# One-hots of an attention sweep made by ScalarE, with turn and gates of a norm behind a block's last group

**Trace summary.** One profiled execution on the slowest core, in us unless ns is written; L12 is line 12 of the kernel. 1 busy time (PEld: TensorE's weight loads), 2 busy tenths in 40 slices (PEclk: granted clock), 3 DMA queues, 4 the chain that ended last, 5 costly groups with the idle time before them and its releaser, 6 DMA issues. The chain is left out here.

```text
span 2948.1 us, 49522 instructions
## 1 busy us (share of the span) xinstructions
PE 2269.8 (77%) x9771; PEld 1564.2 (53%) x9772; DVE 1646.5 (56%) x4332; ACT 412.8 (14%) x1024; POOL 1395.2 (47%) x1470
## 2 busy tenths in 40 slices
PE   5947788998678887777778996776666676765897
PEld 3625556666566665556555663444444444444444
DVE  6786345663344543455556906733566666665455
ACT  0010011121011110111112323321000000001222
POOL 0031577774777776765552002414777665440000
PEclk9978889999788999898898998987887777665888
DMA  1022555554555556554343001003555433230000
GB/s 51 0 79 89 163 162 164 169 170 147 161 164 167 171 165 188 160 144 120 109 114 73 0 18 34 22 9 78 130 128 128 115 99 94 80 78 5 13 16 16
DMA packets 144598, 294.14 MB, mean 100 GB/s; under 512 B 40880, under 2 KB 84804, under 8 KB 144310
## 3 DMA queue, kind: packets, MB, share of 16 engines
q0 software_dynamic: 76416, 230.02, 28.6%
q1 hardware_dynamic: 52572, 44.32, 4.9%
q10 hardware_dynamic: 15572, 19.38, 2.1%
HBM read 269.47 MB, written 24.16 MB: 100 GB/s over the span
## 5 line engine op out<-in xcount | busy, mean ns | idle before, releaser
L620 POOL DMA_INDIRECT ring<-tab,idxc x900 | 865.2, 961 | 351.2 <-issue 317.7
L873 DVE TENSOR_SCALAR oh<-iota,boff,dstf 128x125 bf16<-128x125 f32 x1116 | 339.5, 362 | 427.5 <-PE PS L1600 371.4
L641 POOL DMA_INDIRECT ring<-gtab,idx x392 | 408.4, 1042 | 288.2 <-issue 116.1
L1598 PE MATMUL PS<-ring,oh 128*125 x1116 | 366.6, 328 | 202.8 <-DVE oh L873 107.0
L1600 PE MATMUL PS<-ring,oh 128*125 x2232 | 487.9, 307 | 0.0
L1847 PE MATMUL PS<-bigq,oh 128*125 x976 | 365.4, 538 | 99.9 <-DVE oh L1148 99.8
L1598 PEld LDWEIGHTS PS<-ring,oh 128*125 128x125 bf16 x1116 | 161.5, 145 | 326.0 <-issue 258.2
L1847 PEld LDWEIGHTS PS<-bigq,oh 128*125 128x125 f32 x976 | 244.6, 263 | 162.2 <-issue 111.0
L1600 PEld LDWEIGHTS PS<-ring,oh 128*125 128x125 bf16 x2232 | 313.2, 146 | 11.3 <-issue 6.9
L1532 PE MATMUL PS<-ring 128*125 128x512 bf16 (+1 forms) x812 | 172.6, 365 | 61.8 <-DVE ring L782 60.5
L629 POOL TENSOR_TENSOR bigv<-bigv 125x512 f32<-125x512 f32 x25 | 35.6, 1424 | 293.6 <-DVE bigv L1052 293.6
(11 more groups left out here) (399 smaller groups left out, 3219.9 us busy)
## 6 DMA issues: line engine op xcount, KB each, us to landing
ring<-tab,idxc POOLq DMA_INDIRECT x900
bigq<-drow SPq DMA_DIRECT2D x98, 125.0 KB
tab<-scratch ACTq DMA_DIRECT2D x50, 187.5 KB
wB<-adj SPq DMA_DIRECT2D x25, 305.2 KB
ring<-gtab,idx POOLq DMA_INDIRECT x392
scratch<-in_x_dram ACTq DMA_DIRECT2D x25, 125.0 KB
gtab<-bigv SPq DMA_DIRECT2D x25, 125.0 KB
st<-gtab ACTq DMA_DIRECT2D x25, 125.0 KB
```

What stands on the lines that cost most here:

```text
L620: pool.indirect_dma_start(out=Gs[:, t, 0:3 * D], out_offset=None, in_=tab[L][:, :], in_offset=bass.IndirectOffsetOnAxis(ap=idxc[:, t:t + 1 ...
L641: pool.indirect_dma_start(out=G[:, t % SLOTS, :], out_offset=None, in_=gtab[:, :], in_offset=bass.IndirectOffsetOnAxis(ap=idx[:, t:t + 1], ...
L873: dve.tensor_scalar(ohb[:, u, :], iota[:, :], boff[:, ds(b, 1)], dstf[:, ds((q + base) % NG * U + u, 1)], ALU.add, ALU.is_equal).then_inc( ...
L1598: pe.matmul(S, ohb[:, u, :], row(2 * D, 3 * D + 1), start=first and u == 0, stop=False, skip_group_check=True)
```

**Timings so far.**

| what | value |
|---|---|
| time, median of 3 | 2945.95 us (2941.65 to 2946.58) |
| the profiled execution's own time | 2949.82 us |
| its span in the trace | 2948.1 us |
| attention sweep, first to last of its edge matmuls | 2032.3 to 2698.8 us |
| in 2032 to 2700 us: TensorE, VectorE, ScalarE, GpSimd busy | 460.8, 430.2, 26.0, 397.7 us |
| granted TensorE clock, 2100 to 2200 us and 2600 to 2700 us | 0.83 and 0.65 |
| gathers (GpSimd) issued in 2100 to 2200 us and 2600 to 2700 us | 75 to 76 and 20 |
| groups multiplied in the same stretches | 21 and 16 |

**Reference program.**

```python
h = (x @ W).reshape(n, HEADS, HID)              # 4 heads of 64
a_src = jnp.einsum('nhf,hf->nh', h, att_src)
a_dst = jnp.einsum('nhf,hf->nh', h, att_dst)
e = jax.nn.leaky_relu(a_src[src] + a_dst[dst], 0.2)   # self loops included
m = jax.ops.segment_max(e, dst, num_segments=n)
num = jnp.exp(e - m[dst])
denom = jax.ops.segment_sum(num, dst, num_segments=n)
msg = (num / denom[dst])[:, :, None] * h[src]
out = jax.ops.segment_sum(msg, dst, num_segments=n)
return jax.nn.relu(out.reshape(n, 256) + bias)
```

**Change tried.** The one-hots move from VectorE to ScalarE: there each is `relu(1 - (dst - node)^2)`, first four squares into a new buffer `distance`, then four rectified values into `oh`, each signalled by itself. ScalarE does this ahead of the release of a group's gather slots. In `stream`, ScalarE and TensorE run `late` after a block's last group (`behind=True`); VectorE keeps it before. VectorE waits for ScalarE (`s_block_read`) before it rewrites the two buffers of node numbers. Several semaphores of setup steps are merged (`s_exps`, `s_fold_mm`), which changes no order.

```diff
+        distance = wA[:, 4000:4000 + U * P].rearrange("p (u n) -> p u n", u=U)
...
-        def stream(eng, begin, step, end, late=None):
+        def stream(eng, begin, step, end, late=None, behind=False):
...
-                if late and not first:
+                if late and not first and not behind:
                     late(b - 1)
                 step(b, q1, None if last else b + 1, q1)
                 end(b)
+                if late and not first and behind:
+                    late(b - 1)
...
(VectorE, edges)
-                dve.wait_ge(s_block_iota, b + 1)
-                for u in range(0, U, 2):
-
-                    dve.wait_ge(s_summed[3], n * U + u + 2)
-                    dve.tensor_tensor(oh[:, u:u + 2, :], iotab[:, ds(b % 2, 1), :].broadcast_to((128, 2, P)),
-                                      dstf[:, ds(q % NG * U + u, 2)].rearrange("p (u n) -> p u n", n=1).broadcast_to((128, 2, P)), ALU.is_equal).then_inc(s_onehot[3], 1)
...
(VectorE, begin)
+                if not (isinstance(b, int) and b < 2):
+                    dve.wait_ge(s_block_read, b - 1)
...
(ScalarE)
+            def one_hots(b, q):
+
+                n = q + b
+                act.wait_ge(s_block_iota, b + 1)
+                act.wait_ge(s_onehot[3], n * U + U)
+                act.nop(nofuse=True)
+                for u in range(U):
+                    x = act.activation(distance[:, u, :], iotab[:, ds(b % 2, 1), :].rearrange("p a n -> p (a n)"), ACT.Square, scale=-1.0, bias=dstf[:, ds(q % NG * U + u, 1)])
+                x.then_inc(s_distance, 1)
+                act.wait_ge(s_distance, n + 1)
+                for u in range(U):
+
+                    act.wait_ge(s_summed[3], n * U + u + 1)
+                    act.activation(oh[:, u, :], distance[:, u, :], ACT.Relu, scale=-1.0, bias=ones128[:, 0:1]).then_inc(s_onehot[3], 1)
+
             def freed(b, q, nb, nq):
+
+                one_hots(b, q)
+                if nb is not b:
+                    act.sem_inc(s_block_read, 1)
...
-            stream(act, lambda b: None, freed, lambda b: None, late)
+            stream(act, lambda b: None, freed, lambda b: None, late, behind=True)
...
(TensorE)
+            pe.sem_inc(s_onehot[3], U)
...
-                    pe.wait_ge(s_onehot[3], n * 2 + u // 2 + 1)
+                    pe.wait_ge(s_onehot[3], n * U + u + (U + 1))
...
-            stream(pe, begin, edges, end, late)
+            stream(pe, begin, edges, end, late, behind=True)
```

More of the change, by code:

```diff
@@ L322, in build @@
         s_prep = sem("s_prep")
-        s_kv_sum = sem("s_kv_sum")
         s_fold = sem("s_fold")
+        s_distance = sem("s_distance")
+        s_block_read = sem("s_block_read")
         s_fold_mm = sem("s_fold_mm")
-        s_self_w = sem("s_self_w")
+        s_exps = sem("s_exps")
         s_mix_in = sem("s_mix_in")
@@ L340, in build @@
         s_top2 = sem("s_top2")
-        s_top2_exp = sem("s_top2_exp")
         s_experts = sem("s_experts")
@@ L533, in _ @@
             sp.wait_ge(s_gat_stored, NB * 16)
-            sp.wait_ge(s_self_w, 2)
+            sp.wait_ge(s_exps, 2)
             sp.dma_start(gtab.rearrange("(b p) d -> p b d", p=P)[:, :, D:GR], es8).then_inc(s_es_stored, 16)
@@ L1057, in _ @@
             normed(NB - 1)
-            dve.wait_ge(s_kv_sum, 1)
+            dve.wait_ge(s_fold_mm, 1)
             for c in range(KC):
@@ L1063, in _ @@
             dve.tensor_reduce(mx4, asd[:, :, 0:4].rearrange("p b h -> p h b"), AX.X, ALU.max).then_inc(s_fold, 1)
-            dve.wait_ge(s_fold_mm, 1)
+            dve.wait_ge(s_fold_mm, 2)
             dve.tensor_copy(WqpT, B[0][:, :].rearrange("p (c o) -> p c o", c=KC)).then_inc(s_fold, 1)
@@ L1069, in _ @@
                 dve.tensor_tensor(WqpT[:, c, c * 128:c * 128 + 128], WqpT[:, c, c * 128:c * 128 + 128], ident[:, :], ALU.add).then_inc(s_fold, 1)
-            dve.wait_ge(s_fold_mm, 2)
+            dve.wait_ge(s_fold_mm, 3)
             dve.tensor_reduce(kx, B[7][0:4, 0:P], AX.X, ALU.max).then_inc(s_fold, 1)
@@ L1073, in _ @@
             dve.tensor_scalar(dg4, ident[0:4, 0:4], kx, None, ALU.mult).then_inc(s_fold, 1)
-            dve.wait_ge(s_fold_mm, 3)
+            dve.wait_ge(s_fold_mm, 4)
             dve.tensor_copy(Wpp, B[2][:, :].rearrange("p (c o) -> p c o", c=KC)).then_inc(s_fold, 1)
             dve.tensor_tensor(bpp, B[5][:, 4:4 + KC], b1m, ALU.add).then_inc(s_fold, 1)
-            dve.wait_ge(s_fold_mm, 4)
+            dve.wait_ge(s_fold_mm, 5)
             dve.tensor_copy(mx4, B[7][0:P, 128:132]).then_inc(s_fold, 1)
@@ L1094, in _ @@
             dve.tensor_tensor(wself, wself, gx, ALU.subtract).then_inc(s_fold, 1)
-            dve.wait_ge(s_self_w, 3)
+            dve.wait_ge(s_exps, 3)
             for k in range(3):
@@ L1114, in _ @@
             dve.sem_inc(s_gat, 11)
-            dve.wait_ge(s_self_w, 4)
+            dve.wait_ge(s_exps, 4)
             def masks(b, q):
@@ L1217, in _ @@
             dve.tensor_tensor(gx, gl, wide(g1), ALU.subtract).then_inc(s_top2, 1)
-            dve.wait_ge(s_top2_exp, 1)
+            dve.wait_ge(s_exps, 5)
             dve.tensor_reduce(g1, gx, AX.X, ALU.add).then_inc(s_top2, 1)
@@ L1239, in _ @@
             dve.tensor_tensor(gp, gx, wide(g1), ALU.subtract).then_inc(s_top2, 1)
-            dve.wait_ge(s_top2_exp, 2)
+            dve.wait_ge(s_exps, 6)
             dve.scalar_tensor_tensor(out=gp, in0=gr2, scalar=2.0, in1=gp, op0=ALU.is_lt, op1=ALU.mult).then_inc(s_top2, 1)
@@ L1426, in _ @@
             act.wait_ge(s_fold, 14)
-            act.activation(es8[:, :, 4:8], es8[:, :, 0:4], ACT.Exp, scale=0.2).then_inc(s_self_w, 1)
-            act.wait_ge(s_self_w, 1)
-            act.activation(es8[:, :, 0:4], es8[:, :, 0:4], ACT.Exp).then_inc(s_self_w, 1)
+            act.activation(es8[:, :, 4:8], es8[:, :, 0:4], ACT.Exp, scale=0.2).then_inc(s_exps, 1)
+            act.wait_ge(s_exps, 1)
+            act.activation(es8[:, :, 0:4], es8[:, :, 0:4], ACT.Exp).then_inc(s_exps, 1)
             act.wait_ge(s_fold, 19)
-            act.activation(tab8, tab8, ACT.Exp).then_inc(s_self_w, 1)
+            act.activation(tab8, tab8, ACT.Exp).then_inc(s_exps, 1)
             act.wait_ge(s_fold, 20)
-            act.activation(wself, wself, ACT.Exp).then_inc(s_self_w, 1)
+            act.activation(wself, wself, ACT.Exp).then_inc(s_exps, 1)
             def mix(g, blocks):
@@ L1492, in _ @@
                 act.wait_ge(s_top2, n)
-                act.activation(t, t, ACT.Exp).then_inc(s_top2_exp, 1)
+                act.activation(t, t, ACT.Exp).then_inc(s_exps, 1)
             act.sem_inc(s_experts_out, 2)
@@ L1783, in _ @@
             kv_sum(NB - 1)
-            pe.matmul(psC[:, 0:D], zrow[:, 0:128], zrow[:, 0:D], start=False, stop=True, skip_group_check=True).then_inc(s_kv_sum, 1)
+            pe.matmul(psC[:, 0:D], zrow[:, 0:128], zrow[:, 0:D], start=False, stop=True, skip_group_check=True).then_inc(s_fold_mm, 1)
             pe.wait_ge(s_fold, 2)
```

**Estimate beforehand.** In the attention stage gathers set the pace until about 2250 us, then VectorE at 4.12 us a group, TensorE close behind. 2946 us plus 45 at block ends minus 12 inside blocks gave about 2978 us, range 2905 to 3030.

**Outcome.** New time over old: 1.0177, so slower.

The changed kernel took 2997.99 us (median of 4, 2996.95 to 3003.61) against 2946.26 us before (median of 4): ratio 1.0177, 95% interval 1.0165 to 1.0189. It is slower by 52 us (1.8%). The profiled execution took 3003.61 us, its span was 3001.9 us.

What follows compares the result with a forecast made beforehand.

Steps and rivals of the forecast that it cites:

- The chain at the block's end: Last group's matmuls to next block's first: matmuls, turn and gates, copies, block entry, first one-hots; 9.8 us, before 6.1 us.
- Partly hidden in short blocks because VectorE prepares one group ahead: Late block ends: of +3.7 us, 2 to 4 us counted in some 16 blocks, about +45 us.
- Early blocks hide it behind the gathers: Early blocks, until about 2250 us: gathers set the pace, so the longer block end adds no time.
- The gain inside the blocks: Some 45 groups inside late blocks: 0.2 to 0.3 us saved each, about -12 us.
- TensorE at the low clock: Groups inside blocks: TensorE needs about 4.2 us a group anyway, limiting the gain from 0.74 us less VectorE work.
- the sum, +33 us: Whole kernel: 2946 + 45 - 12, about 2978 us; chance of slower 0.66.
- The strongest way to the other side: Quick ScalarE block entry, TensorE at high clock: 0.74 us back over some 70 groups, about 2895 us; chance of faster 0.28.
- ScalarE's eight activations a group: One-hots on ScalarE in the attention stage: room for eight activations, estimated at 2 us a group.

**Why the prediction was right in direction and cause, and where its terms missed.**

The main cause of the measured 52 us: at each block's end ScalarE's copies had to wait for TensorE's turn and gates (the transposed normed rows, and their product with the gates' weights, that ScalarE copies), these lay behind the last group's matmuls, and ScalarE made the next block's first one-hots only after the copies. The interval from a block's last group to the next block's first grew from 5.98 to 9.28 us on average, 79 us over 24 block ends; 27 us came back between the other groups. This is shown from two sides: with only TensorE's turn and gates put back ahead of the last group the kernel took 2904.74 us, and with only ScalarE's copies taken out of the way, a block later, 2904.71 us, 93 us less than the 2997.99 us of the change, either way. Neither part of the change is a loss by itself: the moved order with VectorE's one-hots took 2949.92 us (ratio to before 1.0005, interval 0.9994 to 1.0017), ScalarE's one-hots in the old order 2924.74 us (ratio 0.9931).

The forecast was 2978 us, range 2905 to 3030, with slower as the likeliest outcome and this chain as its reason: 45 us lost at block ends in the late part of the sweep (here from the ninth block on), 12 us won there inside the blocks. Point by point:

- The chain at the block's end was forecast as 9.8 us, and it took 9.73 us on average from the ninth block on. That this is so close is in part luck. The last group's matmuls (3.6 us forecast, 3.63 on average), the copies (0.7, 0.72) and ScalarE's entry into the block (1.9, 1.87) came as forecast. Closing matmul, turn and gates took 1.53 us where 2.0 was forecast, and squares with the first rectified value 1.98 where 1.6 was; these two nearly cancel.
- "Partly hidden in short blocks because VectorE prepares one group ahead", by which +3.7 us a block was taken as some 2.8 us for each of 16 late blocks, +45 us in all, is a step that failed. From the ninth block on the intervals grew by 58.8 us over 16 block ends, 3.7 us each. VectorE did prepare a group ahead, but then it waited too: the weights of the group after that need a spread (the small matmul that brings the destinations' terms to the edges) that TensorE does only behind the delayed matmuls. In the changed kernel's trace VectorE waited 4.68 us for it at one block's start, and 87.5 us in all from the ninth block on, where it had not waited before:

```profile
2567.14 0.26 DVE L1134 TENSOR_REDUCE ed<-PS 128x32 f32 x1 [4.68 <-PE PS L1856]
```

- "Early blocks hide it behind the gathers" failed too. At the first two block ends the interval did not grow (5.1 us each before, 5.1 and 4.4 after), but there the program has no turn and no gates to run yet: the first turn stands behind the third block's last group. From that one on the interval was 8.4 to 10.4 us, where it had been 5.3 to 6.1, and the first eight blocks together took 7.7 us longer, where nothing was forecast. Nor did the gathers alone set the pace of these blocks: to the ninth block's first matmul it was 324.6 us before, and 307.9 and 308.0 us in the two kernels that cut the chain.
- The gain inside the blocks, forecast as 12 us in late blocks, was 14 us there (rest of the sweep from the ninth block on: 245.8 us before, 231.5 us after) and 27 us over the whole sweep. It was bounded by taking TensorE at the low clock as 4.2 us a group, which was too high: in the changed kernel the second group of a late block followed the first after 3.77 us, with TensorE busy throughout at a granted clock of 0.50 in the stretch looked at (2585.3 to 2589.0 us).
- So the sum, +33 us, fell short of +52 us: 14 us at late block ends and 8 us in the early blocks, less 2 us of the gain.
- The moved order by itself, which was expected before its run to cost 0.7 us a block through TensorE, costs nothing: with the order moved alone the interval at a block's end stayed at 6.0 us. The spread for a block's first group is done ahead of the last group's matmuls already, so that turn and gates run while VectorE still multiplies that group's rows.
- The strongest way to the other side was named as about 2895 us, if ScalarE enters a block quickly and TensorE stays at its high clock. ScalarE's entry did cost 1.9 us; but once the chain was cut it lay beside other work, and the time was 2905 us, with a granted clock of 0.73 or of 0.82 from the ninth block on.

TensorE's clock is not the cause of the 52 us. Over the later part of the sweep the granted clock was 0.69 before and 0.70 after, and the last group's matmuls, the longest step of TensorE in the chain, took 3.6 to 3.8 us before and 3.4 to 3.8 after. The two kernels that cut the chain differ in it and not in time: 0.73 with TensorE's part ahead, 0.82 with the copies a block later. Two lines, one of each of these kernels, over the blocks from the ninth on (stretch, its length, busy us of TensorE, its weight loads, VectorE, ScalarE, GpSimd, then granted clock, DMA share, GB/s). With TensorE's part ahead:

```profile
2337.00:2651.00 314.00, 225.61 (x852) 160.65 (x852) 193.23 (x495) 169.61 (x552) 174.49 (x156) 0.73 0.35 90
```

With the copies a block later:

```profile
2339.00:2654.00 315.00, 204.04 (x846) 140.50 (x847) 194.42 (x494) 166.25 (x552) 178.46 (x154) 0.82 0.34 89
```

The gathers are not the cause either. ScalarE also releases their slots, now behind its one-hots, and from the ninth block on GpSimd waited 138.5 us for it, where it had been 94.6; but in this part the trace of the changed kernel shows no wait of VectorE for a landed gather.

ScalarE's eight activations a group, estimated at 2 us, cost 2.54: 388 ns for a square, 390 ns for a rectified value, 1.27 us for four in a row. This fits beside the 3.4 to 4.2 us a group inside a late block. The Trainium skill, "ScalarE: Activation LUTs", section "What ACT_TABLE_LOAD costs", gives an activation with one per-partition bias 280 ns plus 0.833 ns an element and an overlap of 93 ns between neighbours. Worked out from these, as an estimate, 125 elements take 384 ns, and four in a row 1.26 us. The trace agrees, with its 388 to 390 ns and 1.27 us.

**What to carry to other kernels.**

When work moves to an engine because it idles, look at what that engine does in program order just ahead of the new work: a wait that cost nothing while the engine had nothing urgent behind it (here ScalarE's wait for TensorE's gates) becomes a link of the critical chain. Two moves that are each harmless or good alone can close such a chain together, so each is to be timed by itself as well. The chain can be cut at either link: let the producer run earlier, or take what is consumed a turn later.

**What the runs showed of the hardware that was not expected.**

The high clock for a block's first group is not seen to have bought time. With the copies a block later these matmuls took 2.00 to 2.01 us in every late block (granted clock 1.00, the level of 2.4 GHz), TensorE having just turned and multiplied by the gates; with TensorE's part ahead they took 3.4 to 3.8 us in about two thirds of the late blocks, and the times were 2904.71 and 2904.74 us. With the copies a block later the second group followed the first after 4.16 us on average, with TensorE's part ahead after 3.61 us; in the former TensorE waited for VectorE's weights in between:

```profile
2557.76 2.01 PE L1877 MATMUL PS<-bigq,oh 128*125 x8 [0.76 <-DVE ed L1141]
```

The two kernels differ in their order as well, so that the clock's part by itself is not shown. In the changed kernel, where TensorE had waited for ScalarE 4.2 us on average just before (72.2 us over 17), these matmuls took 3.82 to 3.83 us in all late blocks (granted clock 0.50, the level of 1.2 GHz).

Entering a block costs VectorE and ScalarE the same 1.9 us: in the changed kernel 1.88 us idle on VectorE before the node numbers, 1.90 us on ScalarE before the squares, with no releaser that the profile shows. In the program the reading of the group range and the branch into the loop lie there; which of them takes how much was not tried. But VectorE idled there only 1.10 to 1.17 us in the first three blocks, which are written out in the program, and 1.87 to 1.89 us in the blocks inside the loop over blocks, from its second turn on.
